# A two-layer graph network with tiles of 125 nodes finished inside the edge loops

## The edit

Nodes are cut into 25 tiles of 125, and RING goes from 10 to 8, so that a loop has 25 turns of eight groups and two groups over. In turn `it` of the first loop the tile `it - 1`, whose edges are complete, is started, and tile `it - 2` ends: heads' product, join and normalization, turn, MLP, second normalization, store to a second table, message product and its store. In the second loop tile `it - 1` is updated, normalized and written out. A count of rounds falls back on whole passes where edges don't keep to that order. Only the last tile is worked between the loops and after the second. Square roots, which ScalarE took, become two Newton steps on VectorE. The barriers between the blocks go, the semaphores of the two loops are separate, and three gathers of raw rows at the start go.

```diff
-RING = 10
+RING = 8
+BEHIND, BEHIND2 = 2, 4
...
+        def tile_moments(dve, v, s_step, base, k):
+            nc.vector.bn_stats(t_st[0:TN, :], v).then_inc(s_step, 1)
...
+            nc.vector.bn_aggr(t_mv[0:TN, :], t_st[0:TN, :]).then_inc(s_step, 1)
...
+            for i, scaled in enumerate((var, t_root[0:TN, 3:4])):
+                nc.vector.reciprocal(part_root, root).then_inc(s_step, 1)
...
+                nc.vector.scalar_tensor_tensor(out=root, in0=part_root, scalar=scaled, in1=root, op0=ALU.mult,
+                                               op1=ALU.add).then_inc(s_step, 1)
...
+            # TensorE, first loop, after the turn of group off
+            def nodes(it, off, new, old):
+                if new and off == 5:
+                    tile_heads(pe, it - 1)
+                if old and off == 7:
+                    pe.wait_ge(s_nxc, it - 1)
+                if new and off == 7:
+                    tile_turn(pe, it - 1)
+                if old and off == 7:
+                    tile_target(pe, it - 2)
+                if old and off == 0:
+                    tile_first(pe, it - 2)
+                if old and off == 2:
+                    tile_second(pe, it - 2)
+                if old and off == 4:
+                    tile_turn_output(pe, it - 2)
...
+            # ScalarE, first loop
+                if old and off == 0:
+                    tile_turned(act, it - 2)
+                if old and off == 1:
+                    tile_gelu(act, it - 2)
+                if old and off == 4:
+                    store_tile(act, it - 2)
+                if new and off == 4:
+                    tile_sums(act, it - 1, False)
+                if old and off == 5:
+                    tile_turned_output(act, it - 2)
+                if old and off == 7:
+                    store_target(act, it - 2)
...
+            # VectorE, first loop
+                if new and off == 6:
+                    tile_join(dve, it - 1)
+                if old and off == 3:
+                    tile_output(dve, it - 2)
...
             # second loop: TensorE
                 transpose_rows(it, off + 1, [0, 1])
+                if first and update and off == BEHIND2 + 2:
+                    update_first(pe, it - 1, False)
                 counts(it, off - 1)
...
                 hidden(it, off)
+                if first and update and off == 7:
+                    update_second(pe, it - 1)
...
             # second loop: VectorE
                 add_sums(it, off - 1, b[0])
+                if first and update and off == RING:
+                    update_output(dve, it - 1)
...
-        nc.all_engine_barrier(sems_to_clear=loop_range)
...
+            @block.tensor          # between the loops
             def _(pe):
+                tile_heads(pe, LAST_T)
+                tile_turn(pe, LAST_T)
+                tile_first(pe, LAST_T)
+                tile_second(pe, LAST_T)
+                tile_turn_output(pe, LAST_T)
+                tile_target(pe, LAST_T)
                 second_edges_tensor(pe, 0, True)
```

More of the change, by code:

```diff
@@ L21 @@
 EPS = 1e-5
[L23 to L27, removed]
+TN = 125
+NT = NODES // TN
+assert NT * TN == NODES
+LAST_T = NT - 1
+NP = 3200
 PART = 12
 A, B = slice(0, PART), slice(PART, NT)
-PART2 = 16
-A2, B2 = slice(0, PART2), slice(PART2, NT)
-CHUNKS = [(c, min(c + CHUNK, NP)) for c in range(0, NP, CHUNK)]
+CHUNK = 4 * TN
+CHUNKS = [(c, min(c + CHUNK, NODES)) for c in range(0, NODES, CHUNK)]
 NC = len(CHUNKS)
-NC_A = sum(b <= PART * P for _, b in CHUNKS)
-NC_A2 = sum(b <= PART2 * P for _, b in CHUNKS)
+NC_A = sum(b <= PART * TN for _, b in CHUNKS)
+SPLIT = (slice(0, 112), slice(112, TN))
 J = 4
@@ L107, in build @@
         acc = sb("acc", [P, HEADS, NP])
+        msgT = sb("msgT", [P, NP])
         base0 = sb("base0", [1, 2, G])
@@ L224, in build @@
         s_base = sem("bases_ready")
[L225 to L229, removed]
+        s_idx1 = [sem(f"sources_in_{i}") for i in range(RING)]
+        s_tgt1 = [sem(f"targets_in_{i}") for i in range(RING)]
+        s_ea1 = [sem(f"edge_features_in_{i}") for i in range(RING)]
+        s_turn1 = sem("gather_turn")
         s_zt = sem("rows_transposed")
@@ L246, in build @@
         s_acc = sem("sum_updated")
+        edge_sems1 = [s_base, *s_idx1, *s_tgt1, *s_ea1, s_turn1, s_zt, s_ztc, s_sc, s_other, s_sm, s_smt, s_cm, s_bc,
+                      s_fold, s_mn, s_bt, s_df, s_xe, s_e, s_agg, s_kept, s_acc]
+        s_na = sem("tile_sums_copied")
+        s_no = sem("tile_heads_product")
+        s_nd = sem("tile_vector_step")
+        s_nh = sem("tile_attention_normalized")
+        s_nt = sem("tile_turned")
+        s_nc = sem("tile_turned_copied")
+        s_n1 = sem("tile_mlp_first")
+        s_ng = sem("tile_mlp_gelu")
+        s_n2 = sem("tile_mlp_second")
+        s_nx = sem("tile_first_layer_out")
+        s_nxs = sem("tile_first_layer_kept")
+        s_nxt = sem("tile_out_turned")
+        s_nxc = sem("tile_out_turned_copied")
+        s_nr = sem("tile_target_product")
+        s_nrc = sem("tile_target_copied")
+        s_xo = sem("first_layer_rows_out")
+        s_ro = sem("target_rows_out")
+        node_sems1 = [s_na, s_no, s_nd, s_nh, s_nt, s_nc, s_n1, s_ng, s_n2, s_nx, s_nxs, s_nxt, s_nxc, s_nr, s_nrc, s_xo,
+                      s_ro]
+        s_base2 = sem("bases_ready_again")
+        s_idx2 = [sem(f"sources_in_again_{i}") for i in range(RING)]
+        s_tgt2 = [sem(f"targets_in_again_{i}") for i in range(RING)]
+        s_ea2 = [sem(f"edge_features_in_again_{i}") for i in range(RING)]
+        s_win = [sem(f"target_window_in_{i}") for i in range(RING)]
+        s_turn2 = sem("gather_turn_again")
+        s_zt2 = sem("message_rows_transposed")
+        s_ztc2 = sem("message_rows_copied")
         s_one = sem("targets_marked")
@@ L249, in build, with numbers @@
         s_hid = sem("hidden_ready")
[L250 to L255, removed]
+        s_agg2 = sem("messages_summed")
+        s_acc2 = sem("message_sum_updated")
+        edge_sems2 = [s_base2, *s_idx2, *s_tgt2, *s_ea2, *s_win, s_turn2, s_zt2, s_ztc2, s_one, s_pre, s_hid, s_agg2,
+                      s_acc2]
+        s_u1 = sem("update_first")
+        s_u1c = sem("update_relu")
+        s_u2 = sem("update_second")
+        s_ud = sem("update_vector_step")
+        s_y = sem("update_normalized")
+        s_yo = sem("update_rows_written")
+        node_sems2 = [s_u1, s_u1c, s_u2, s_ud, s_y, s_yo]
+        def numbers(*sems):
+            n = [s.num for s in sems]
+            assert n == list(range(n[0], n[0] + len(n)))
+            return range(n[0], n[-1] + 1)
+        edge_range1, all_range1 = numbers(*edge_sems1), numbers(*edge_sems1, *node_sems1)
+        edge_range2, all_range2 = numbers(*edge_sems2), numbers(*edge_sems2, *node_sems2)
         steps = [0]
@@ L287, in normalize @@
[L287 to L293, removed]
+            link(dve, nc.vector.tensor_scalar(sums, sums, 1.0 / D / 16, EPS / 16, ALU.mult, ALU.add))
+            root, part_root = stat[0:TN, 3, part], stat[0:TN, 4, part]
@@ new lines, in center @@
+            link(dve, nc.vector.tensor_scalar(root.bitcast(I32), sums.bitcast(I32), 1, None, ALU.arith_shift_right))
+            link(dve, nc.vector.tensor_scalar(root.bitcast(I32), root.bitcast(I32), float(ROOT_GUESS), None, ALU.add))
+            for i in range(2):
+                link(dve, nc.vector.reciprocal(part_root, root))
+                link(dve, nc.vector.scalar_tensor_tensor(out=part_root, in0=part_root, scalar=4.0 ** i, in1=sums,
+                                                         op0=ALU.mult, op1=ALU.mult))
+                link(dve, nc.vector.tensor_tensor(root, root, part_root, ALU.add))
@@ L376, in all_groups @@
                 do(STEPS, off, True)
[L378 to L398, removed]
+        p_no = banks[0:TN, 6, 0:HEADS * (D + 1)]
@@ new lines, in tile_turn, with tile_turned, tile_first, tile_gelu @@
+        def tile_turn(pe, t):
+            pe.wait_ge(s_nh, t + 1)
+            nc.tensor.transpose(p_nt, t_h[0:TN, :], ident[0:TN, 0:TN]).then_inc(s_nt, 1)
+        def tile_turned(act, t):
+            act.wait_ge(s_nt, t + 1)
+            nc.scalar.copy(t_cols[:, 0, :], p_nt).then_inc(s_nc, 1)
+        def tile_first(pe, t):
+            pe.wait_ge(s_nc, t + 1)
+            nc.tensor.matmul(p_n1, W1N[:, :], t_cols[:, 0, :], start=True, stop=True).then_inc(s_n1, 1)
+        def tile_gelu(act, t):
+            act.wait_ge(s_n1, t + 1)
+            nc.scalar.activation(t_cols[0:D, 1, :], p_n1, ACT.Gelu).then_inc(s_ng, 1)
@@ L502, in first_edges_tensor @@
                     turn(it, off, b[off])
+                    if first:
+                        nodes(it, off, True, old)
+            if first:
+                pe.wait_ge(s_norm2, 1)
+                pe.wait_ge(s_late, 16 * len(late_loads))
+                nc.tensor.matmul(banks[0:D + 1, 7, 384:384 + D], norm_mlp[:, :], W1B[:, :], start=True,
+                                 stop=True).then_inc(s_w1, 1)
```

(232 more changed lines are left out.)

648 lines of the change are left out of this document (309 added, 339 removed).

## What the kernel has to compute

```python
# layer 0 (h = layernorm(x))
q, k, v = heads(h @ Wq + bq), heads(h @ Wk + bk), heads(h @ Wv + bv)
e = heads(edge_attr @ We)
alpha = sum(q[tgt] * (k[src] + e), -1) / sqrt(C)
a = segment_softmax(alpha, tgt)                       # running maximum in the kernel
out = segment_sum(a * (v[src] + e), tgt) @ Wp + bp + x
out = gelu(layernorm(out) @ W1 + b1) @ W2 + b2 + out
x = layernorm(x + out)
# layer 1
m = relu([x[src], x[tgt], edge_attr] @ mW1 + mb1) @ mW2 + mb2
agg = segment_sum(m, tgt)
x = layernorm(x + relu([x, agg] @ uW1 + ub1) @ uW2 + ub2)
```

## Baseline

| what | value |
|---|---|
| median of 3 runs | 2180.31 us (2179.77 to 2183.97) |
| profiled execution: own time, span | 2180.12 us, 2178.3 us |
| PE, PEld busy | 1767.4 us (81%), 1585.5 us (73%) |
| POOL busy | 1549.8 us (71%) |
| DVE busy | 857.8 us (39%) |
| ACT busy | 380.9 us (17%) |
| indirect gathers on POOL | 1616, mean 946 ns |

### Profiler output for the unedited kernel

One profiled execution on the slowest core, in us unless ns is written; L12 is line 12 of the kernel. 1 busy time (PEld: TensorE's weight loads), 2 busy tenths in 40 slices (PEclk: granted clock), 3 DMA queues, 4 the chain that ended last, 5 costly groups with the idle time before them and its releaser, 6 DMA issues. The chain is left out here.

```text
span 2178.3 us, 39021 instructions
## 1 busy us (share of the span) xinstructions
PE 1767.4 (81%) x10520; PEld 1585.5 (73%) x10521; DVE 857.8 (39%) x2999; ACT 380.9 (17%) x697; POOL 1549.8 (71%) x1632
## 2 busy tenths in 40 slices
PE   5898888888888888888888888788887787787786
PEld 2897777777777777777667777677776676666674
DVE  5565555555555555555632222222221222212223
ACT  3222222221222222222121111111111111111111
POOL 6777777777777777777137777777777777777770
PEclk9999999999999999999996666775667767767766
DMA  4222222222222222222122222222222222222210
GB/s 74 40 43 41 40 39 40 41 41 40 40 41 41 40 40 40 41 40 34 25 62 46 45 43 44 44 44 44 43 44 43 44 43 44 44 43 44 43 35 18
DMA packets 410766, 91.38 MB, mean 42 GB/s; under 512 B 373642, under 2 KB 384751, under 8 KB 410724
## 3 DMA queue, kind: packets, MB, share of 16 engines
q0 software_dynamic: 51936, 53.15, 13.1%
q1 hardware_dynamic: 357708, 37.56, 12.3%
q10 hardware_dynamic: 1080, 0.20, 0.0%
HBM read 86.61 MB, written 4.08 MB: 42 GB/s over the span
## 5 line engine op out<-in xcount | busy, mean ns | idle before, releaser
L364 POOL DMA_INDIRECT z<-source_rows,idx x1616 | 1528.8, 946 | 554.4 <-issue 492.0
L961 DVE COPY zT<-banks 128x512 f32<-128x512 f32 x202 | 139.6, 691 | 798.0 <-PE banks L874 695.1
L439 PEld LDWEIGHTS banks<-queryT,zT 97*128 97x128 f32 x1616 | 441.8, 338 | 5.3 <-issue 4.6
L439 PE MATMUL banks<-queryT,zT 97*128 x1616 | 429.9, 370 | 4.0 <-issue 4.0
L874 PE MATMUL banks<-ident,z 128*128 128x128 f32 x808 | 269.0, 385 | 180.3 <-DMA z<-source_rows,idx 164.6
L429 PE MATMUL banks<-ident,z 128*128 128x128 f32 x808 | 304.6, 430 | 120.8 <-DMA z<-source_rows,idx 116.9
L883 PE MATMUL banks<-Wg,zT 128*128 128x128 f32 x1616 | 335.9, 373 | 4.8 <-DMA Wg<-target_rows 4.8
L901 PEld LDWEIGHTS banks<-z,hid 128*128 128x128 f32 x1616 | 319.0, 273 | 20.1 <-ACT hid L939 1.3
L874 PEld LDWEIGHTS banks<-ident,z 128*128 128x128 f32 x808 | 177.2, 243 | 214.3 <-issue 184.5
L901 PE MATMUL banks<-z,hid 128*128 128x32 f32 x1616 | 331.7, 319 | 0.5 <-ACT hid L939 0.3
L429 PEld LDWEIGHTS banks<-ident,z 128*128 128x128 f32 x808 | 202.1, 280 | 147.0 <-DMA z<-source_rows,idx 120.1
(11 more groups left out here) (140 smaller groups left out, 1232.5 us busy)
## 6 DMA issues: line engine op xcount, KB each, us to landing
z<-in_edge_attr_dram SPq DMA_DIRECT2D x404, 64.0 KB, 2.3
z<-source_rows,idx POOLq DMA_INDIRECT x1616, 2.4
idx<-in_src_dram SPq DMA_DIRECT2D x404, 2.0 KB, 1.6
tgt<-in_dst_dram SPq DMA_DIRECT2D x404, 2.0 KB
Wg<-target_rows SPq DMA_DIRECT2D x202, 16.0 KB
target_rows<-acc SPq DMA_DIRECT2D x6, 256.0 KB, 2.3
X<-in_x_dram SPq DMA_DIRECT2D x2, 384.0 KB, 3.8
source_rows<-X SPq DMA_DIRECT2D x1, 512.0 KB, 3.8
```

The costliest lines, as they stand in the source:

```text
L364: nc.gpsimd.indirect_dma_start(z[:, s, j, 0:D], None, source_rows[:, :], bass.IndirectOffsetOnAxis(ap=idx[:, s, j:j + 1].bitcast(U32), axi ...
L439: last = nc.tensor.matmul(p_s[:, :, 0, j, :], zT[0:ZF, off % 2, j * P:(j + 1) * P], queryT[0:ZF, :, bass.ds(base, W)], start=True, stop=True)
L961: nc.vector.tensor_copy(zT[:, off % 2, :], p_zt[:, off % 2, :]).then_inc(s_ztc, 1)
```

## Forecast, written ahead of the run

It took GpSimd's gathers to pace both loops: 2180 - 47 (gap) - 24 (end) + 3 (head) = 2112 us. With first-loop losses of 10 to 25 us and up to 10 in the second, likeliest 2132, range 2100 to 2195.

## Measured

The kernel now needs 0.81% less time.

The changed kernel takes 2160.91 us (median of 6 runs, 2156.68 to 2169.51); the kernel before, in runs beside it, 2180.04 us (2175.21 to 2183.97). The ratio is 0.9919, with a 95% interval of 0.9895 to 0.9943: faster by 0.8%, where 2.2% had been forecast. The time lies within the stated range, and the gain is less than half of the forecast one (19 of 48 us). The profiled execution took 2157.22 us, its span 2155.3 us.

The account below looks back on a forecast made before the run.

Parts of the forecast that it names:

- gathers still pace the loops: Both edge loops: GpSimd's gathers, about 5 us a group, set the pace with the node work moved under them; sum 2112 us.
- up to 10 more had been allowed: Second loop: shorter blocks, but at clock 0.50 TensorE only just keeps the pace, so up to 10 us more lost.
- The length of a turn, 41 us: Loop turn of eight groups: 29 + 3 us, plus 14 matmul records (2.3 us) and VectorE blocks of 3.6 and 2.9 us.
- the loop's turn-round: Where a loop turns round after eight groups: 3 us lost, added to the groups' 29 us.
- 10 to 25 us in the first loop: First loop: expected loss from absorbing the tiles, some 10 to 25 us.
- the gap between the loops, put at 35 us: Between the loops: 35 of 82 us stay as drain, one tile's chain, store and branch; 47 us saved.
- a drain of about 13 us: Between the loops: draining the last groups stays, about 13 us.
- 14 for the chain: Between the loops: one tile's some 35 small VectorE steps, six short matmuls and a GELU with table load, 14 us.
- 6 for store and branch: Between the loops: the store and branch stay, 6 us.
- The end was put at 28 us: After the last gather: drain 15, branch and one update tile 13, so 28 of 52 us stay; 24 saved.
- The head, 3 us lost: Start of the kernel: eight more small steps for each of two parts, 3 us lost.
- The forecast's way to a slower kernel: Loops: each tile stalls TensorE for all its waits, turns take 44 us, second loop loses 30; total about 2240 us.

## Review

### Why the forecast gain came in at less than half

The main cause: in the first loop every tile puts two blocks of small VectorE steps, 3.9 and 3.1 us, between one group's scores and the next, and TensorE, which runs in order, stands through them. A turn of eight groups then takes 41.1 us, where its gathers take 40.0, so the gathers no longer pace the loop: it lasts 1042.1 us instead of 1011.0, and the gap behind it stays at 52.2 us. With the square root left out of the tiles, 1.3 us less in each block, the kernel took 2123.12 us instead of 2160.91; with seven more small steps in each it took 2232.27.

A lower clock of TensorE is not the cause. From 200 to 1000 us its transposition of gathered rows took 431 ns on average in the kernel before and 408 in the changed one, and with the square root left out the gathers set the pace again at a granted clock of 0.54 in this stretch, where the changed kernel had 0.56.

The forecast was 2132 us, and the profiled execution took 2157, 25 more: 17 in the gap (52.2 for 35), 13 in the two loops (33 lost, where the sum has about 20), 0.5 in the head, less 5 at the end (22.6 for 28).

- That gathers still pace the loops with the node work under them, from which the sum starts: right for the second loop (1009.8 us before, 1011.6 after, where up to 10 more had been allowed), in which one update tile a turn with 3 us of VectorE left the gathers unstopped. Not for the first.
- The length of a turn, 41 us, forecast by adding 14 matmul records and two VectorE blocks, waited out in full, to 32 us: measured 41.1. That the sum fits so well is in part luck. The blocks were put at 3.6 and 2.9 us and measured 3.9 and 3.1; from 200 to 1000 us TensorE stood 7.0 us a turn for the scores behind them, 1.5 us at the loop's turn-round, where 3 had been forecast, and a tile has 12 matmul records in the trace and not 14.
- The loss that was made of it, 10 to 25 us in the first loop, was too small: 31.1. Some 25 us are the longer turns; with the square root left out of the tiles the loop took 1019.5 us. About 6 had no term in the forecast: the ring of eight fills once, at 67 us, because TensorE starts late, and the gathers stop for 5.4 us. The kernel before, with only its ring cut from ten groups to eight, shows the same stop (6.2 us) and took 2184.99 us against 2180.13.
- **The step that failed** is the gap between the loops, put at 35 us, with a drain of about 13 us as in the kernel before, whose TensorE kept up with the gathers (14.7 us measured). The same forecast had TensorE falling behind, and one that falls behind has nearly a whole ring still to do when the last gather ends: seven groups were summed after it, against five before. Measured after the last gather: 28.0 us until the last group is summed; 6.5 for the branch, a table load, the copy of the sums and the start of the product; 11.1 for the tile's chain; 4.0 in which its finished rows wait; 2.6 for their store and the first gather. Together 52.2. The forecast's terms were 13 for the drain, 14 for the chain and 6 for store and branch; they add up to 33, not to the 35 it gives, a slip that is small beside the 15 us of the drain. With the square root left out of the tiles five groups were left, the drain was 16.6 us and the gap 40.9: both are 11.4 us shorter, so the drain makes the gap.
- The 4.0 us had no term either: the store of the last rows is issued by SyncE, behind the 24 loads that the second loop starts with and the reading of its bases. That it is this queue is read from the timeline; no kernel with another order was run.
- The end was put at 28 us and took 22.6: the drain there is 10.0 us (15 forecast, 14.7 in the kernel before). That saving was luck: it goes with TensorE's granted clock, 1.00 (2.4 GHz) in this drain and 0.50 (1.2 GHz) in the one of the kernel before, which the forecast had no term for. Why the clock stood higher there is not shown.
- The head, 3 us lost to square roots done in small steps on VectorE: 3.5 measured from start to first gather; how much of it is the added steps and how much the stores' new shape was not separated.
- The forecast's way to a slower kernel, a turn of 44 us and a total near 2240, did not come about, but it was only 14 small steps a turn away: with them added, a turn took 43.8 us and the kernel 2232.27.

The forecast did not price ScalarE's table loads by themselves. The trace has two of 1283 ns in every turn of the first loop, and with GELU replaced by a copy, which takes them out, the kernel took 2159.16 us, no measurable gain. The Trainium skill, "ScalarE: Activation LUTs", section "What ACT_TABLE_LOAD costs", gives about 1283 ns for a load, which the trace repeats, and a drain of some 1380 ns on top; an estimate by that page is 2 x 2.66 us x 24 tiles, or 128 us, if all of it held up TensorE. The trace shows no such drain: at one tile the load ends at 1090.15 us, the GELU runs from 1090.16 to 1090.43, and the next load starts at 1090.44. The run with the copy bears out no lost time.

### What to carry to other kernels

Before work is moved under a loop that another engine paces, add up what a whole turn needs on the engine that runs in order, with every wait that the new work puts into its stream, counted in full; the other engine's idle share hid almost nothing here, where the new steps stand in one piece between its part and the next group's. If the sum passes the pace, the loss is paid twice: in every turn, and again in the drain behind the loop, which then holds nearly a full ring of work (seven of eight groups here). Small steps count there by their number: of the 7 us, 2.6 were fourteen steps on one value per partition.

### What the runs showed of the hardware

The time of a small VectorE step grows far less in these rows than the number of its values. In the tiles a reciprocal of one value per partition takes 164 ns and an addition of 64 values 213 to 237 ns (changed kernel, 200 to 1000 us); a reciprocal of six values per partition takes 192 ns in the kernel before. The Trainium skill, "VectorE: DVE Perf Modes", section "The TRN2 errata — SBUF-src ops pay a fixed extra latency per instruction", says that operations reading SBUF, the on-chip buffer, are slowed by a fixed cost per instruction, not by a factor. The trace agrees: six times the values take a reciprocal 1.2 times as long, and 64 values, in another operation, 1.3 to 1.4 times.

The row of the granted clock can say 1.00 where matmuls run at the lower level. Stretches of the kernel before and then of the changed one (length; busy time of PE, PEld, DVE, ACT and POOL; clock; DMA share; GB/s):

```profile
1035.00:1039.00 4.00, 2.76 (x17) 2.71 (x16) 2.11 (x10) 0.72 (x2) 0.00 (x0) 1.00 0.04 8
```

```profile
1074.00:1077.00 3.00, 2.90 (x30) 2.70 (x28) 2.12 (x12) 0.76 (x4) 0.00 (x0) 1.00 0.00 0
1059.00:1062.00 3.00, 3.00 (x19) 3.00 (x18) 1.51 (x8) 0.08 (x1) 2.17 (x3) 0.50 0.17 24
```

In the changed kernel the score product and the transposition behind it start 0.18 us apart at clock 1.00 (1074.69 and 1074.87 us) and 0.32 us apart at clock 0.50 (1060.09 and 1060.41). In the kernel before, where the row says 1.00, a product and the matmul behind it are 0.32 us apart (1036.56 and 1036.88), as at 0.50, and in its whole first loop no transposition of gathered rows took less than 421 ns (280 in the changed kernel at 1.00). So the clock row from 200 to 1000 us, 1.00 before and 0.56 after, shows no slowdown: the first loop ran at 1.2 GHz before and mostly so after. The forecast's 60 records in 10 us, read where the row says 1.00, are thus TensorE's pace at 1.2 GHz. The row before stands at 1.00 from the start, while the matmuls draw together only at 1142.7 us. The Trainium skill, "TensorE: Matmul & The Clock Gate", section "Part 1: The HAM clock gate (the "warmup" mystery)", has the lower clock as the state that TensorE starts from, and the spacing of the matmuls agrees with it where the clock row does not.

What the higher clock gives back shows in the drain of the second loop, about three groups in every run. Its stretch in the kernel before and then in the changed one:

```profile
2126.30:2141.03 14.73, 13.79 (x77) 12.13 (x76) 2.18 (x11) 1.79 (x3) 0.01 (x1) 0.50 0.01 3
```

```profile
2132.70:2142.68 9.98, 7.85 (x79) 6.89 (x78) 4.68 (x25) 1.79 (x3) 0.00 (x1) 1.00 0.05 9
```

The changed kernel with seven more small steps in each block, and with GELU replaced by a copy, had 1.00 there and took 10.0 us each; with the square root left out it had 0.61 and took 14.2, and the kernel before with a ring of eight had 0.50 and took 14.8.
